# A four-layer convolution network on one core: border rows written in the MLP stage, skewed sampling units with sums in PSUM and five slots, and a last front in split fp32r

**Profile.** The page is one execution under the profiler, slowest core; times in us unless marked ns, Lnnn a source line. Parts: engine busy times, 40 slices in busy tenths (PEclk is TensorE's granted clock), DMA queues, the critical chain, the costliest instruction groups (busy, mean ns, idle before and its releaser), DMA issues. The chain is left out here.

```text
span 4276.4 us, 66562 instructions
## 1 busy us (share of the span) xinstructions
PE 3904.4 (91%) x18504; PEld 2388.6 (56%) x18504; DVE 2967.6 (69%) x4476; ACT 2575.5 (60%) x4592; POOL 2083.5 (49%) x1857
## 2 busy tenths in 40 slices
PE   5999999999999999999998999888779377969999
PEld 3555555555555555555556888547667243435553
DVE  7888888888888888888886333538898833235552
ACT  5899999999999999999994333322112420113331
POOL 0555555555555555555552555216676500036663
PEclk8999999999999999999999999989889677989999
DMA  1200000000000000000002000239999812453312
GB/s 48 101 12 10 9 9 11 10 10 9 9 12 9 10 9 9 12 10 9 9 9 82 1 1 1 79 101 377 367 370 393 299 47 71 145 128 70 70 41 79
DMA packets 146916, 326.80 MB, mean 76 GB/s; under 512 B 45736, under 2 KB 46760, under 8 KB 145788
## 3 DMA queue, kind: packets, MB, share of 16 engines
q1 hardware_dynamic: 105340, 174.46, 13.2%
q0 software_dynamic: 41472, 151.01, 9.0%
HBM read 246.14 MB, written 79.04 MB: 76 GB/s over the span
## 5 line engine op out<-in xcount | busy, mean ns | idle before, releaser
L557 POOL TENSOR_TENSOR cpb_sum<-cpb_tab 128x512 f32<-128x512 f32 x1028 | 1045.9, 1048 | 965.3 <-DVE cpb_r L687 965.0
L668 ACT ACTIVATE cpb_h<-cpb_z,net_vec 128x512 f32<-128x512 f32 x1536 | 1006.0, 697 | 50.5 <-PE cpb_z L608 37.9
L605 PE MATMUL cpb_z<-cpb_r,cpb_w2a 128*128 128x512 f32 x2048 | 858.5, 419 | 23.5 <-DVE cpb_h L728 23.5
L687 DVE SCALAR_TENSOR_TENSOR cpb_r<-cpb_sum,cpb_r 128x512 fp32r<-128x512 f32 x1024 | 695.5, 710 | 187.8 <-ACT cpb_r L662 187.8
L606 PE MATMUL cpb_z<-cpb_r,cpb_w2b 128*128 128x512 f32 x2048 | 801.1, 391 | 0.0
L608 PE MATMUL cpb_z<-cpb_r,cpb_w2a 128*128 128x512 f32 x2048 | 799.7, 390 | 0.0
L687 DVE SCALAR_TENSOR_TENSOR cpb_r<-cpb_z,cpb_r 128x512 fp32r<-128x512 f32 x1028 | 661.8, 685 | 160.4 <-ACT cpb_r L662 154.6
L662 ACT ACTIVATE cpb_r<-cpb_z 128x512 fp32r<-128x512 f32 x1028 | 560.5, 604 | 127.7 <-PE cpb_z L592 127.7
L662 ACT ACTIVATE cpb_r<-cpb_sum 128x512 fp32r<-128x512 f32 x1024 | 598.5, 648 | 2.0 <-POOL cpb_sum L557 2.0
L605 PEld LDWEIGHTS cpb_z<-cpb_r,cpb_w2a 128*128 128x128 f32 x2048 | 383.9, 187 | 365.8 <-issue 301.0
L1559 DVE SCALAR_TENSOR_TENSOR dc_acc<-dc_g,dc_wt,dc_acc 128x512 f32<-128x512 f32 x560 | 444.7, 800 | 58.0 <-DMA dc_g<-conv_out,dc_idx 42.0
(11 more groups left out here) (344 smaller groups left out, 5196.7 us busy)
## 6 DMA issues: line engine op xcount, KB each, us to landing
conv_out<-dc_ys SPq DMA_DIRECT2D x576, 64.0 KB, 6.1
cpb_log<-log_dram SPq DMA_DIRECT2D x66, 256.0 KB, 3.1
qk_parts<-gn_r SPq DMA_DIRECT2D x64, 256.0 KB, 2.0
dc_wr<-in_dc_wT SPq DMA_DIRECT2D x9, 1024.0 KB, 6.0
bias_dram<-cpb_bst SPq DMA_DIRECT2D x520, 8.0 KB
net_x<-in_x SPq DMA_DIRECT2D x8, 1024.0 KB, 9.4
sa_qa<-qk_parts SPq DMA_DIRECT2D x16, 512.0 KB
sa_ka<-qk_parts SPq DMA_DIRECT2D x16, 512.0 KB
```

The source lines that it names most:

```text
L557: pool.tensor_tensor(SUM[:, r, :].rearrange("p (y x) -> p y x", x=W), TAB[:, slot, r, 0, :].unsqueeze(1).broadcast_to([P, NF // W, W]), TA ...
L605: pe.matmul(z2[:, bank, :], W2A[:], R1[:, k, :], start=True, stop=False)
L668: act.activation(H2[:, t % 8, :], z2[:, t % 3, :], ACT.Relu, bias=V("cpb_b2")).then_inc(h2a, 1)
L687: v.scalar_tensor_tensor(R2[:, t % RING, :], first_layer(t), 0.0, R1[:, t % RING, :].bitcast(F32), ALU.max, ALU.subtract).then_inc(r2_read ...
```

**Starting point.**

| what | value |
|---|---|
| median of 3 runs | 4279.25 us |
| profiled execution, own time | 4278.21 us |
| its span | 4276.4 us |
| mean granted clock of TensorE | 0.952 |
| busy PE / DVE / ACT / POOL | 3904.4 / 2967.6 / 2575.5 / 2083.5 us |
| DMA moved | 326.80 MB |
| sampling operations (line 1559) start | from 2880.9 to 3416.8 us |
| first matmul of v in layer 3's front | 3584.91 us |

**Computes.**

```python
# layer 0, end: MLP over channels
x = x + mlp_w2 @ gelu(mlp_w1 @ bn2(x) + mlp_b1) + mlp_b2
# layer 1: deformable 3x3 convolution, gated
d = instance_norm(pw_w @ depthwise3x3(x[:, :256]) + pw_b)
off = conv3x3(d, off_w)                    # 18 offsets a pixel
# nine taps, each sampled bilinearly at 4 pixels (zero outside the image), then dc_w, dc_b
out = deform_conv(d, off, dc_w, dc_b)
# a layer norm, a sigmoid, d and a pooled gate then make the new x
# layer 2: linear attention, x = x + gamma * attention(x)
# layer 3: self attention
h = group_norm(x, 32)
qkv = h @ W_qkv + b_qkv                    # the front
x = x + attention(q, k, v) @ W_out + b_out
```

**Change tried.**

1. The zero stores to the borders of the six tables move from layer 1 to SyncE's queue in the MLP stage (with a tile of 256 columns instead of 512, so each row is written in two pieces).
2. In layer 1, GpSimd clears only the used border of the padded d instead of all of it, and no longer clears a `ZERO` tile.
3. The gather ring has five slots instead of four. Two units are interleaved on VectorE, and the partial sums of most units stand in PSUM; only the fourth operation of a unit writes `ACC`.
4. x comes back from DRAM in four pieces, the last three each after a given number of units, instead of in one load.
5. Layer 2 splits layer 3's weights into high and low fp32r parts: 12 casts on ScalarE, 12 subtractions on GpSimd.
6. Layer 3's front splits the normalised x (ScalarE, then two operations of VectorE for each 512 columns) and takes three fp32r matmuls for each product.

```diff
@@ layer0_mlp, sync
+            sp.wait_ge(blank, 1)
+            for rows in itertools.chain(*g["conv_out"]):
+                for r0 in (0, HP * HP - edge):
+                    sp.dma_start(rows[r0:r0 + edge, :].rearrange("r (k c) -> r k c", k=2),
+                                 ZERO[0:edge, :].unsqueeze(1).broadcast_to([edge, 2, C // 2])).then_inc(borders, 16)
...
+            sp.wait_ge(borders, 16 * 18)
@@ layer1
-        SLOTS, GR, YR = 3, 4, 4
+        SLOTS, GR, YR = 3, 5, 4
...
-                    sp.dma_start(rows[0:edge, :], ZERO[0:edge, :]).then_inc(borders, 16)
-                    sp.dma_start(rows[HP * HP - edge:, :], ZERO[0:edge, :]).then_inc(borders, 16)
...
-            sp.dma_start(X[:].rearrange("p t n -> p (t n)"), x_spill).then_inc(x_back, 16)
+            for n, units in enumerate((0, LAST[1] + 1, LAST[2] - 4, LAST[3] - 4)):
+                cols = slice(n * NF, (n + 1) * NF)
+                if units:
+                    sp.wait_ge(sampled, units)
+                sp.dma_start(X[:, :, cols], x_spill.rearrange("p (t n) -> p t n", t=CT)[:, :, cols]).then_inc(x_back[n], 16)
...
-            pool.memset(DP[:], 0.0).then_inc(zeroed, 1)
+            pool.memset(images[:, :, 1:H + 3:H + 1, 1:W + 3], 0.0).then_inc(zeroed, 1)
+            pool.memset(images[:, :, 2:H + 2, 1:W + 3:W + 1], 0.0).then_inc(zeroed, 1)
             pool.memset(OFW[:], 0.0).then_inc(zeroed, 1)
-            pool.memset(ZERO[:], 0.0).then_inc(zeroed, 1)
...
-            pool.wait_ge(borders, 16 * 3 * SLOTS * B)
...
-            def sample(u, tap, b, c):
+            def step(w, k):
...
+                held = pn[:, w % 4, :] if w < HELD else o
+                so_far = held if k else DCB[:] if tap == 0 else o
...
+                v.scalar_tensor_tensor(o if k == 3 else held, G[:, w % GR, k // 2, (k % 2) * C:(k % 2 + 1) * C],
+                                       WT[:, k, col:col + 1], so_far, ALU.mult, ALU.add
+                                       ).then_inc(part[k] if k < 3 else sampled, 1)
...
+            for u in range(TILES + 1):
+                if u < TILES:
+                    step(u, 0)
+                if u:
+                    step(u - 1, 2)
+                if u < TILES:
+                    step(u, 1)
+                if u:
+                    step(u - 1, 3)
@@ layer2, gpsimd and scalar
+                if n == 1:
+                    for i, (whole, high, low) in enumerate(PIECES):
+                        pool.wait_ge(split_h, i + 1)
+                        pool.tensor_tensor(low, whole, high.bitcast(F32), ALU.subtract).then_inc(split_l, 1)
...
+                if b == 0:
+                    act.wait_ge(weights_in, 64)
+                    for whole, high, low in PIECES:
+                        act.copy(high, whole).then_inc(split_h, 1)
@@ layer3_front
+            def three(out, w, wl, x, xl, first, last):
+                pe.matmul(out, w, x, start=first, stop=False)
+                pe.matmul(out, wl, x, start=False, stop=False)
+                return pe.matmul(out, w, xl, start=False, stop=last)
...
-                    mm = pe.matmul(pv[:, i % 2, :], HN[:, k, i * P:(i + 1) * P], WV[:, k, :],
-                                   start=(k == 0), stop=(k == CT - 1))
+                    mm = three(pv[:, i % 2, :], HH[:, k, pix], HL[:, k, pix], WVH[:, k, :], WVL[:, k, :], k == 0, k == CT - 1)
...
+            def parts(i):
...
+                v.tensor_copy(HH[:, m, col], FULL[:, m, :]).then_inc(hh_ready, 1)
+                v.wait_ge(hh_ready, i + 1)
+                v.tensor_tensor(HL[:, m, col], FULL[:, m, :], HH[:, m, col].bitcast(F32), ALU.subtract).then_inc(hl_ready, 1)
```

More of the change, by code:

```diff
@@ L1 @@
 from contextlib import ExitStack
+import itertools
 import math
@@ L883, in layer0_mlp @@
         FULL = s.sb("full", [P, 2, NF])
+        ZERO = s.sb("zero", [P, C // 2])
+        blank, borders = s.sem("blank"), s.sem("borders")
         py = s.ps("py", [P, CT, NF])
@@ L911, in _ @@
         def _(sp):
+            sp.wait_ge(blank, 1)
+            HP = H + 4
+            edge, gaps = 2 * HP + 2, H - 1
+            for rows in itertools.chain(*g["conv_out"]):
+                for r0 in (0, HP * HP - edge):
+                    sp.dma_start(rows[r0:r0 + edge, :].rearrange("r (k c) -> r k c", k=2),
+                                 ZERO[0:edge, :].unsqueeze(1).broadcast_to([edge, 2, C // 2])).then_inc(borders, 16)
+                middle = rows[edge + W:edge + W + gaps * HP, :].rearrange("(y x) c -> y x c", x=HP)[:, 0:4, :]
+                sp.dma_start(middle.rearrange("y x (k c) -> y (x k) c", k=2),
+                             ZERO[0:gaps, :].unsqueeze(1).broadcast_to([gaps, 8, C // 2])).then_inc(borders, 16)
             for sem in g["spent"]:
                 sp.sem_clear(sem)
+            sp.wait_ge(borders, 16 * 18)
         @block.tensor
@@ L1023, in _ @@
         def _(pool):
+            pool.memset(ZERO[:], 0.0).then_inc(blank, 1)
             for n in range(NT):
@@ L1125, in layer1 @@
         GA = s.sb("ga", [P, CT, B, 2])
-        ZERO, DCB = s.sb("zero", [P, C]), s.sb("dcb", [P, C])
+        DCB = s.sb("dcb", [P, C])
         LM, LR, LN = (s.sb("lm", [P, NT, 4, 2]), s.sb("lr", [P, NT, 4]), s.sb("ln", [P, NT, 4]))
@@ L1132, in layer1 @@
         x_spill = nc.dram_tensor("x_spill", (P, CT * TOK), F32).ap()
-        table = [[nc.dram_tensor(f"conv_out{u}{b}", (HP * HP, C), F32).ap() for b in range(B)] for u in range(SLOTS)]
+        table = g["conv_out"]
         ORDER = [(tap, b) for tap in range(TAPS - 2) for b in range(B)] + [(tap, b) for b in range(B)
@@ L1152, in layer1 @@
                                                               s.sem("gate"))
-        borders, idx_ready = s.sem("borders"), s.sem("idx_ready")
+        idx_ready = s.sem("idx_ready")
         wh_ready, wl_ready = s.sem("wh_ready"), s.sem("wl_ready")
@@ L1157, in layer1 @@
         gathered = [s.sem(f"gathered{r}") for r in range(GR)]
-        part, sampled = s.sem("part"), s.sem("sampled")
+        part, sampled = [s.sem(f"part{k}") for k in range(3)], s.sem("sampled")
         l_mean, l_var, l_std, l_rstd, l_shift, normed = (s.sem("l_mean"), s.sem("l_var"), s.sem("l_std"), s.sem("l_rstd"),
@@ L1161, in layer1 @@
         n_mm, sig, d_whole, gated, x_back, x_ready = (s.sem("n_mm"), s.sem("sig"), s.sem("d_whole"), s.sem("gated"),
-                                                      s.sem("x_back"), s.sem("x_ready"))
+                                                      [s.sem(f"x_back{n}") for n in range(NT)], s.sem("x_ready"))
         block = s.block()
@@ L1167, in layer1 @@
         LAST = [(PLACE[TAPS - 1, n // 2]) * CHUNKS + (n % 2) * 4 + 4 for n in range(NT)]
+        HELD = LAST[0] - 4
         def tap_tiles(tap):
@@ L1190, in _ @@
                 sp.dma_start(OFW[:, k, :, 0:18], d["off_wT"].rearrange("t (k p) o -> k p t o", p=P)[k]).then_inc(w_in, 16)
[L1191 to L1195, removed]
-                    sp.dma_start(rows[0:edge, :], ZERO[0:edge, :]).then_inc(borders, 16)
-                    sp.dma_start(rows[HP * HP - edge:, :], ZERO[0:edge, :]).then_inc(borders, 16)
-                    middle = rows[edge + W:edge + W + gaps * HP, :].rearrange("(y x) c -> y x c", x=HP)[:, 0:4, :]
-                    sp.dma_start(middle, ZERO[0:gaps, :].unsqueeze(1).broadcast_to([gaps, 4, C])).then_inc(borders, 16)
             weights(1)
@@ L1213, in _ @@
             sp.wait_ge(y_mm, TILES)
-            sp.dma_start(X[:].rearrange("p t n -> p (t n)"), x_spill).then_inc(x_back, 16)
-            sp.wait_ge(borders, 16 * 3 * SLOTS * B)
+            for n, units in enumerate((0, LAST[1] + 1, LAST[2] - 4, LAST[3] - 4)):
[3 more added lines that the diff above has]
+                sp.dma_start(X[:, :, cols], x_spill.rearrange("p (t n) -> p t n", t=CT)[:, :, cols]).then_inc(x_back[n], 16)
             sp.wait_ge(wr_in, 16 * TAPS)
-            sp.wait_ge(x_back, 16)
+            for n in range(NT):
+                sp.wait_ge(x_back[n], 16)
         @block.gpsimd
@@ L1222, in _ @@
             pool.memset(XP[:, :, 1:H + 1, 0:W + 2:W + 1], 0.0).then_inc(edged, 1)
-            pool.memset(DP[:], 0.0).then_inc(zeroed, 1)
+            images = DP[:].rearrange("p m b h w -> p (m b) h w")
+            pool.memset(images[:, :, 1:H + 3:H + 1, 1:W + 3], 0.0).then_inc(zeroed, 1)
+            pool.memset(images[:, :, 2:H + 2, 1:W + 3:W + 1], 0.0).then_inc(zeroed, 1)
             pool.memset(OFW[:], 0.0).then_inc(zeroed, 1)
-            pool.memset(ZERO[:], 0.0).then_inc(zeroed, 1)
             def weights_low(tap):
@@ L1281, in _ @@
             pe.wait_ge(w_in, 16 * CT)
+            pe.wait_ge(zeroed, 3)
             pe.wait_ge(d_ready, CT * B)
@@ L1356, in _ @@
                                ).then_inc(dw_ready, 1)
-            act.wait_ge(zeroed, 1)
             def weights_high(tap):
@@ L1548, in _ @@
             v.wait_ge(dcb_in, 16)
-            def sample(u, tap, b, c):
```

(90 more changed lines are left out.)

**Effect.** Faster: a run takes 1.8% less time than it did.

The changed kernel takes 4202.06 us (median of 4 runs, 4199.1 to 4203.61), against 4279.66 us for the kernel before (4 runs, 4275.34 to 4280.5). The ratio is 0.982 with a 95% interval of 0.9803 to 0.9837: 77.6 us less. The profiled execution has a span of 4201.8 us, 74.6 us less than before.

A forecast was written before the change was run, and what follows sets the result against it. The prediction held VectorE and the DMA engines (share 0.97) near their limit in layer 1's sampling stage. It summed 4279 - 20 (sampling) - 12 (weights' wait) - 7 (memset) - 28 (layer 3's front) + 4 (layer 2) = 4216 us, range 4194 to 4240.

The forecast's parts named there:

- Layer 3's front, 28 us forecast: Layer 3's front: three fp32r matmuls at 0.68 us replace one fp32 at 0.83 us; 30 us over 192 products, less 2.
- The 2 us held back for a late start of the split operands: Layer 3's front: the start of the split gives back 2 us of the 30 us gain.
- The way to 4340 us: Layer 3's front: late split operands and halved TensorE clock cost 100 us more, about 4340 us; chance of slower 0.03.
- The start of the gathers, 19 us forecast as two terms: Ahead of layer 1's sampling: 12 us from the second tap's weights loading earlier, 7 us from the first depthwise operations.
- 12 us for the border stores: Ahead of layer 1's sampling: ScalarE's 24.6 us wait for weights behind border stores; 12 us counted, TensorE's chain coming free soon after.
- 7 us for GpSimd's long memset: Layer 1's first depthwise operations average 3330 ns beside GpSimd's large memset, later ones 810; 7 us to gain.
- The sampling stage, 20 us forecast: Layer 1's sampling: skew, PSUM sums and fifth slot together save 20 us.
- the step that failed: Layer 1's sampling: skew cuts VectorE's unit time, but DMA share 0.97 leaves some 3%, about 15 us, to win.
- The first half: Layer 1's sampling: the skew cuts VectorE's unit from 3.11 to about 2.65 us.
- the second: Layer 1's sampling: DMA share 0.97 leaves some 3%, about 15 us, before DMA alone sets the pace.
- Layer 2, 4 us more forecast: Layer 2: splitting the weights, 12 subtractions on GpSimd mostly in idle time and 12 ScalarE casts, costs 4 us.

**Why the total was right and one of its steps wrong.**

The forecast was 4216 us, in a range of 4194 to 4240; the kernel takes 4202 us instead of 4279 us. The gain of 77.6 us has three main causes. Cheaper matmuls in layer 3's front give 33 us, and the border stores taken out of the way of the second tap's weights give 26.6 us (each undone alone). The third is the sampling stage, from the first sampling operation to the last, which is 19.4 us shorter: the fifth slot alone takes 21.7 us off it, skew and PSUM sums put 9.2 us back, and 6.9 us are saved where x is loaded.

**Layer 3's front, 28 us forecast, 34.8 us in the trace, 33 us when undone alone.** The mechanism was right: three fp32r matmuls take less TensorE time than one in fp32, and TensorE is busy throughout. The term was mis-sized. A product in fp32 was read as 20/24 = 0.83 us from the count in a 20 us stretch; by first and last start it is 109.4/128 = 0.855 us, and 0.855 - 0.675 = 0.18 us over 192 products is 34.6 us. The 2 us held back for a late start of the split operands were not needed. The way to 4340 us, late operands and TensorE's granted clock at half, did not come: the matmuls for q and k are 389 ns each throughout, as in the MLP stage, and the granted clock is 1.00, its upper level, from 3590 to 3676 us.

**The start of the gathers, 19 us forecast as two terms, 25.4 us in the trace.** The forecast took 12 us for the border stores, as TensorE would come free soon after, and 7 us for GpSimd's long memset. Before, TensorE had started the first tap at 2825.95 us and stood still for want of copies, because ScalarE's cast waited until 2850 us for the second tap's weights behind the border stores. With only the border stores put back, the kernel loses 26.6 us, and the first gather is at 2871.5 us as before, although the memset is short and the offsets are ready 8 us sooner: shorter work ahead of a wait with a fixed end gives nothing. Without the stores, TensorE starts the first tap at 2819.1 us, and the first gather follows 27.8 us later, at 2846.9 us. An estimate from these times: 27.8 us after TensorE's old start the first gather would be at 2853.8 us, so 17.4 of the 25.4 us belong to the stores, and the other 8 us to the earlier start of the first tap, most of it the first depthwise operation (2.16 instead of 8.38 us). So the 7 us were about right and the term of 12 us was mis-sized. The stores moved beside the old long memset were not tried. In the MLP stage the stores cost nothing that can be seen: layer 1's first depthwise operation starts at 2720.4 to 2724.0 us in six kernels that have them there, at 2721.9 and 2722.9 us in two that have not.

**The sampling stage, 20 us forecast, 19.4 us in the trace, and the step that failed.** The forecast said that the skew would cut VectorE's time for a unit from 3.11 to 2.65 us, and that a DMA share of 0.97 left some 3% to win before the DMA engines set the pace. The first half came true (2.7 us) and was not what the stage needed; the second read a share as a ceiling. With the old order and sums in SBUF, five slots give 396 GB/s where four give 374 GB/s, 6% more, and the kernel then takes 4188.8 us against 4209.0 us. So the fifth slot alone is worth 20 us (21.7 us of the stage). In the old, plain order VectorE holds one slot while it adds; skewed it holds two, since a unit is finished only after the next one has begun. Skew and PSUM sums together give 7 us (12.5 us of the stage) only where the number of slots left for gathers stays the same (four plain, 4209.0 us; five skewed, 4202.1 us); at an equal number of slots they cost 13 us with five (9 us of the stage) and 53 us with four (4262.2 against 4209.0 us). The stage follows how many gathers can be in flight: 332 and 339 GB/s with two slots left for them, 374 and 382 with three, 396 with four. The change thus paid for its skew with the slot it added: three slots are left for gathers, as before.

Of the stage's 19.4 us, 12.5 are the difference between four plain slots and five skewed. The other 6.9 us stayed when the old loop with four slots was put back. The traces put them at the load of x, which the forecast did not count, though that was not undone alone. That kernel and the one before are in step within 1.2 us for 129 units. Then, beside the load of x in one piece, the kernel before has VectorE wait 9.4 us for a gather, and its gathers stay 7.3 us behind; with four plain slots and x in four pieces no wait of the last 24 units is over 1.0 us. The forecast lumped skew, PSUM sums and fifth slot together, gave the gain to the skew, held the DMA engines to be nearly full and left the load of x out; that 20 us is close to 19.4 us is luck.

Skew and PSUM sums were not tried apart, but the last 24 units have their sums in SBUF in every kernel. With four slots they take 97.9 us skewed, 87.6 us plain and, with three slots, 97.5 us plain, so there the order alone costs as much as a slot. With five slots these units do not suffer from it (84.1 against 87.4 us), and what the sums in PSUM do in the first 120 stays open. So does where the 12.5 us come from. One thing that differs is GpSimd's time to issue a gather, 0.94 us in the median in the changed kernel against 1.18 us with four plain slots.

**Layer 2, 4 us more forecast, 1.1 us in the trace.** With the split of the weights left out layer 2 takes 137.7 us, with it 135.0 to 140.5 us in six kernels: no cost that can be told from its spread.

**What to carry to other kernels.**

Before interleaving two consumers of a ring of buffers, count the buffers that stay free for loads: here the interleaving, with sums in PSUM, took 13% off a unit's work and cost 13 us, and the plain order with the same five buffers was the best kernel measured. A DMA share near 1 does not say that no more bytes can be moved; add or remove one buffer and see whether the rate moves. Where two delays lie on one chain, price them along the chain: cutting the earlier one gives nothing until the later wait is gone. And a large load that is needed late should come in pieces when small ones are being waited for beside it.

**What the runs showed of the hardware.**

The DMA share of a stretch went past 1 (1.01 at 396 GB/s) while 0.97 went with 374 GB/s and 0.93 with 332 GB/s: from the last to the first the rate rose by 19% and the share by 9%. The Trainium skill, page "SBUF — State Buffer", section "A bandwidth-pool intuition that's wrong (but worth ruling out)", puts HBM to one core at about 358 GB/s, as half of a stack's bandwidth for two cores. Here, with one core at work, 396 GB/s, reads and writes together, held for 400 us, and the measurement decides.

Only VectorE operations with both tensors in SBUF were stretched by GpSimd's subtraction of the weights, not those with a sum in PSUM: in the kernel with skew and four slots one of these lay wholly within such a subtraction (2940.58 us) and took 0.74 us. All instructions of the sampling line in the kernel after (shortest, median and longest in ns):

```profile
L1579 DVE SCALAR_TENSOR_TENSOR dc_pn<-dc_g,dc_wt,dc_pn x240: 740/748/756, 2857.3 to 3289.6; 128x512 f32<-128x512 f32 x120
L1579 DVE SCALAR_TENSOR_TENSOR dc_acc<-dc_g,dc_wt,dc_pn x120: 731/740/746, 2861.7 to 3290.9; 128x512 f32<-128x512 f32 x120
L1579 DVE SCALAR_TENSOR_TENSOR dc_pn<-dc_g,dc_wt,dc_acc x104: 746/759/5558, 2916.2 to 3285.8; 128x512 f32<-128x512 f32 x104
```

And one such pair in the timelines of VectorE and GpSimd:

```profile
3105.95 5.55 DVE L1579 SCALAR_TENSOR_TENSOR dc_pn<-dc_g,dc_wt,dc_acc 128x512 f32<-128x512 f32 x1
```

```profile
3106.35 4.58 POOL L1245 TENSOR_TENSOR net_conv_w<-dc_wr,net_conv_w 128x2048 fp32r<-128x2048 f32 x1
```

The VectorE operation, 0.76 us otherwise, starts 0.40 us before the other and ends 0.57 us after it (3111.50 and 3110.93 us), while the subtraction is no longer than usual. The Trainium skill, page "SBUF — State Buffer", section "SBUF: two separate sides", says that VectorE and GpSimd share a pair of ports as an exclusive lock, and that a VectorE operation with two SBUF inputs needs it against a GpSimd operation that reads SBUF. The trace agrees in which forms are held (5558 ns at most against 756 ns). The sums in PSUM did not avoid the loss, as the first operation of a unit still reads `ACC`. By this rule, moving that read to PSUM as well would free VectorE of the seven such stalls in the stage; it was not tried, and as the gathers set the pace, it is open what the kernel would gain.
